# The end of six pipelined layers: the closing layer norm moved inside, and a PSUM bank for each piece of the last feed-forward

**Profile.** How to read it: one execution, slowest core, us unless ns; L and a number is a source line. 1 busy time by engine, 2 the same in 40 slices (tenths; PEclk the granted TensorE clock), 3 DMA queues, 4 the chain that set the end, 5 groups by cost and what they waited for, 6 DMA issues and landing times. The chain is left out here.

```text
span 1190.5 us, 45166 instructions
## 1 busy us (share of the span) xinstructions
PE 1088.7 (91%) x17822; PEld 873.8 (73%) x17822; DVE 912.1 (77%) x2068; ACT 827.8 (70%) x2261; POOL 606.1 (51%) x541
## 2 busy tenths in 40 slices
PE   7667999996899999999999999999999999999974
PEld 3544555554788888888888888888888888888853
DVE  4964877674888888888888888888888888888822
ACT  2115887772667777777787777787777778777753
POOL 3313743343655565556666556556556655556620
PEclk9787999998999999999999999999999999999986
DMA  3002000001443444334434454345443345334310
GB/s 99 1 1 99 1 1 0 0 0 42 121 112 97 128 130 114 101 101 130 123 101 118 108 137 106 96 113 135 127 103 100 104 134 129 106 99 113 86 35 18
DMA packets 159340, 103.23 MB, mean 87 GB/s; under 512 B 14080, under 2 KB 157568, under 8 KB 159296
## 3 DMA queue, kind: packets, MB, share of 16 engines
q1 hardware_dynamic: 159296, 102.64, 32.4%
HBM read 70.49 MB, written 25.82 MB: 81 GB/s over the span
## 5 line engine op out<-in xcount | busy, mean ns | idle before, releaser
L1234 POOL TENSOR_TENSOR la_qk<-la_qk,la_rn 128x512 f32<-128x512 f32 x192 | 200.2, 1043 | 262.6 <-ACT la_rn L1307 260.9
L1224 POOL TENSOR_TENSOR la_qk<-la_t 128x512 f32<-128x512 f32 x192 | 245.0, 1276 | 90.7 <-DVE la_t L1182 90.7
L1049 PE MATMUL psum<-la_Wqkv,la_xs 128*128 128x256 f32 x768 | 203.8, 388 | 26.4 <-DMA la_xs<-Z 14.8
L1181 DVE TENSOR_TENSOR la_t<-psum,la_tab 128x512 f32<-128x512 f32 x192 | 132.6, 690 | 71.5 <-PE psum L1049 69.1
L1049 PEld LDWEIGHTS psum<-la_Wqkv,la_xs 128*128 128x128 f32 x768 | 141.6, 191 | 56.4 <-issue 27.8
L1256 ACT COPY la_V<-psum 128x256 f32<-128x256 f32 x192 | 71.0, 370 | 110.2 <-PE psum L1054 109.5
L1190 DVE TENSOR_REDUCE la_sf<-la_sq 128x8 f32<-128x512 f32 x192 | 130.1, 678 | 15.1 <-ACT la_sq L1278 15.1
L1278 ACT ACTIVATE la_sq<-psum 128x512 f32<-128x512 f32 x192 | 114.1, 594 | 28.1 <-DVE la_t L1182 18.0
L1182 DVE TENSOR_TENSOR la_t<-psum,la_tab 128x512 f32<-128x512 f32 x192 | 130.7, 681 | 0.0
L1054 PEld LDWEIGHTS psum<-la_Wqkv,la_xs 128*128 128x128 f32 x768 | 116.9, 192 | 10.2
L1054 PE MATMUL psum<-la_Wqkv,la_xs 128*128 128x128 f32 x768 | 117.5, 276 | 0.0
(11 more groups left out here) (195 smaller groups left out, 2356.1 us busy)
## 6 DMA issues: line engine op xcount, KB each, us to landing
la_VW<-la_VD SPq DMA_DIRECT2D x384, 128.0 KB, 2.8
la_VD<-la_V SPq DMA_DIRECT2D x96, 256.0 KB, 2.1
la_Wqkv<-in_la_wqkv SPq DMA_DIRECT2D x48, 192.0 KB, 2.9
la_Wo<-in_la_wo SPq DMA_DIRECT2D x48, 64.0 KB, 2.4
la_W<-in_la_w SPq DMA_DIRECT2D x6, 341.0 KB, 3.1
la_xs<-Z SPq DMA_DIRECT2D x24, 64.0 KB, 1.9
la_xf<-Z SPq DMA_DIRECT2D x24, 64.0 KB, 2.0
la_xs<-Z SPq DMA_DIRECT2D x24, 63.8 KB, 2.0
```

Source lines behind the costliest of these rows:

```text
L1049: o = nc.tensor.matmul(ps[0][:, i * 2 * P:(i + 1) * 2 * P], xs[:, i * P:(i + 1) * P], Wqkv[:, p, 0:2 * P], start=True, stop=True)
L1181: nc.vector.tensor_tensor(t1[a][:, :], ps[0][:, :], tab[:, bass.ds(j // B * 2 * HALF, HALF)], ALU.mult).then_inc(s["t1"], 1)
L1224: nc.gpsimd.tensor_tensor(swap(qk[p % 4]), swap(t1[a]), swap(t2[a])[:, :, ::-1, :], ALU.add).then_inc(s["rot"], 1)
L1234: nc.gpsimd.tensor_tensor(heads(qk[p % 4][:, :]), heads(qk[p % 4][:, :]), bc(rn[a][:, :], LD), ALU.mult).then_inc(s["qk"], 1)
```

**Starting point.**

- time, median of 3 runs: 1188.52 us (1183.85 to 1191.09)
- the profiled execution's own time: 1192.25 us
- its span: 1190.5 us
- busy over the span: PE, DVE, ACT, POOL: 91%, 77%, 70%, 51%
- last attention residual (line 1202) starts: 1149.37 us
- store of the result issued (line 121) from: 1186.74 us

**Reference program.**

```python
x = layernorm(x + time_mix(x))
x = layernorm(x + cross_attention(x, ctx))
y = x
for i in range(6):
    y = attn_layer(shift_tokens(y), Wqkv[i], ..., Wo[i]) + y      # 16 heads of 64, windows of 32
    y = ffn_layer(shift_tokens(y), ln_g[i], ln_b[i], W1[i], b1[i], W2[i], b2[i]) + y
return layernorm(x + y)

def shift_tokens(t):         # the second 64 channels come from the token before
    a, s = split(t, 2, -1)
    return concatenate([a, pad(s, one token in front)[:, :-1]], -1)

def ffn_layer(x, g, b, W1, b1, W2, b2):
    xn = (x - mean(x)) / sqrt(var(x) + 1e-5) * g + b
    a, gate = split(xn @ W1 + b1, 2, -1)      # 341 wide each
    return a * gelu(gate) @ W2 + b2
```

**Change tried.** The two drain steps that held only feed-forward work become a hand-ordered `tail`. There the last batch's shifted copy is made by VectorE from `X` and not by two transfers; each inner piece has its own PSUM bank (1, 2, 3); GELU reads the gate from its bank with the bias in the activation, and one VectorE instruction adds the other half's bias and multiplies; GpSimd's and ScalarE's parts of the feed-forward's norm go to VectorE; the two last batches' output products have banks 6 and 5. The last layer norm is in the same block: batches 0 and 1 together, 512 columns wide, in slots 5 to 7 of the first drain step, batches 2 and 3 at the very end. The addition of the layers' input is split likewise. The store goes in three transfers.

```diff
-        layer_norm(nc, g, 2, g["Z"], g["X"], out=t["out"])
...
-        for p in range(PAIRS):
-            slot(STEPS + 1, p, lambda d: False, False, True, True)
-        for p in range(PAIRS):
-            slot(STEPS + 2, p, lambda d: False, False, False, True)
...
     sync:
-        shifted(xf, B - 1, s["xf_in"])
+        for i, cols in enumerate((early, *piece)):
+            sp.wait_ge(ln["normed"], LNS + i + 1)
+            sp.dma_start(t["out"][:, cols], X0[:, cols]).then_inc(ln["stored"], 16)
+        sp.wait_ge(ln["stored"], 48)
...
     tensor, at the end of a slot:
+            if not live(0) and p == 5:
+                pe.wait_ge(s["x0"], 2)
+                nc.tensor.matmul(ps[4][:, :], g["ones"][:, :], X[:, early], start=True, stop=True).then_inc(ln["mean"], 1)
+            if not live(0) and p == 7:
+                pe.wait_ge(ln["squared"], LNS + 1)
+                nc.tensor.matmul(ps[4][:, :], g["ones"][:, :], sq[0][:, :], start=True, stop=True).then_inc(ln["var"], 1)
+
+        def tail():
+            pe.wait_ge(s["xs0"], 4)
+            nc.tensor.matmul(ps[0][:, lane[0]], g["ones"][:, :], xf[:, :], start=True, stop=True).then_inc(s["mean"], 1)
+            pe.wait_ge(s["sqf"], STEPS)
+            nc.tensor.matmul(ps[0][:, lane[1]], g["ones"][:, :], sqf[:, :], start=True, stop=True).then_inc(s["var"], 1)
...
+            pe.wait_ge(s["xng"], STEPS)
+            for c, (f0, n) in enumerate(FC):
+                nc.tensor.matmul(ps[1 + c][0:n, lane[1]], W1[:, INNER + f0:INNER + f0 + n], xc[:, :], start=True, stop=True)
+                nc.tensor.matmul(ps[1 + c][0:n, lane[0]], W1[:, f0:f0 + n], xc[:, :], start=True, stop=True).then_inc(s["hg"], 1)
...
+            for c, (_, n) in enumerate(FC):
+                o = nc.tensor.matmul(ps[6][:, 0:T], W2[0:n, c, :], av[0:n, c, :], start=(c == 0), stop=(c == len(FC) - 1))
+            o.then_inc(s["w2"], 1)
+            for c, (_, n) in enumerate(FC):
+                _, cols, to = ends[c]
+                pe.wait_ge(s["hs"], STEPS + c)
+                o = nc.tensor.matmul(ps[5][:, 0:T], W2[0:n, c, :], to[0:n, cols], start=(c == 0), stop=(c == len(FC) - 1))
+            o.then_inc(s["w2"], 1)
...
     vector, at the start of a slot:
+            if not live(0) and p == 5:
+                dve.wait_ge(s["x2"], STEPS - 2)
+                nc.vector.tensor_tensor(X[:, early], X[:, early], X0[:, early], ALU.add).then_inc(s["x0"], 1)
+            if not live(0) and p == 6:
+                dve.wait_ge(ln["mean"], LNS + 1)
+                nc.vector.tensor_tensor(t1[0][:, :], X[:, early], ps[4][:, :], ALU.subtract).then_inc(ln["centred"], 1)
...
+        def tail():
+            last = piece[1].start
+            dve.wait_ge(s["x1"], STEPS)
+            nc.vector.tensor_scalar(xf[0:64, :], X[0:64, last:last + T], 1.0, None, ALU.mult).then_inc(s["xs0"], 1)
+            nc.vector.tensor_scalar(xf[64:P, 1:T], X[64:P, last:last + T - 1], 1.0, None, ALU.mult).then_inc(s["xs0"], 1)
...
+            nc.vector.scalar_tensor_tensor(xc[:, :], xc[:, :], vec[:, 6:7], sqf[:, :], ALU.mult, ALU.mult).then_inc(s["xn"], 1)
+            dve.wait_ge(s["xn"], STEPS)
+            nc.vector.tensor_scalar(xc[:, :], xc[:, :], vec[:, 7:8], None, ALU.add).then_inc(s["xng"], 1)
...
+            nc.vector.tensor_tensor(av[:, :, :], av[:, :, :], gt[:, :, :], ALU.mult).then_inc(s["hs"], 1)
+            for c, (_, n) in enumerate(FC):
+                gate, cols, to = ends[c]
+                dve.wait_ge(s["gelu"], STEPS + c)
+                nc.vector.scalar_tensor_tensor(to[0:n, cols], ps[1 + c][0:n, lane[0]], vec[0:n, c:c + 1], gate[0:n, cols], ALU.add, ALU.mult).then_inc(s["hs"], 1)
...
     scalar, at the end of a slot:
+            if not live(0) and p == 6:
+                act.wait_ge(ln["centred"], LNS + 1)
+                nc.scalar.activation(sq[0][:, :], t1[0][:, :], ACT.Square).then_inc(ln["squared"], 1)
+            if not live(0) and p == 7:
+                act.wait_ge(ln["var"], LNS + 1)
+                nc.scalar.activation(sq[0][:, :], ps[4][:, :], ACT.Ln, bias=eps[:, 0:1]).then_inc(ln["logvar"], 1)
+                act.wait_ge(ln["logvar"], LNS + 1)
+                nc.scalar.activation(sq[0][:, :], sq[0][:, :], ACT.Exp, scale=-0.5).then_inc(ln["rstd"], 1)
...
+            nc.scalar.preload_act_table_set(GELU)
+            act.wait_ge(s["gb"], 3 * (STEPS - 1))
+            nc.scalar.activation(gt[:, :, :], gt[:, :, :], ACT.Gelu).then_inc(s["gelu"], 1)
+            for c, (_, n) in enumerate(FC):
+                gate, cols, _ = ends[c]
+                act.wait_ge(s["hg"], 3 * (STEPS - 1) + c + 1)
+                nc.scalar.activation(gate[0:n, cols], ps[1 + c][0:n, lane[1]], ACT.Gelu, bias=vec[0:n, 3 + c:4 + c]).then_inc(s["gelu"], 1)
+            nc.scalar.preload_act_table_set(LN_EXP)
```

More of the change, by code:

```diff
@@ L72, in build, with layer_norm @@
             local_layers(nc, g, scope)
-        layer_norm(nc, g, 2, g["Z"], g["X"], out=t["out"])
-def layer_norm(nc, g, turn, src, dst, out=None):
+def layer_norm(nc, g, turn, src, dst):
     ps, s, before = g["ps"], g["ln"], turn * B
@@ L114, in _ @@
                 nc.scalar.activation(sq[:, col[c]], sq[:, col[c]], ACT.Exp, scale=-0.5).then_inc(s["rstd"], 1)
[L116 to L122, removed]
 def time_mix(nc, g, scope):
@@ L926, in local_layers @@
     half = [slice(h * LD, (h + 1) * LD) for h in range(2)]
+    ln, LNS = g["ln"], 2 * B
+    early, piece = slice(0, 2 * T), [slice(2 * T, 3 * T), slice(3 * T, 4 * T)]
+    lane = [slice(0, T), slice(T, 2 * T)]
+    ends = [(t2[0], lane[0], qk[0]), (t2[0], lane[1], qk[0]), (t2[1], lane[0], qk[1])]
     def run(eng, slot):
@@ L1025, in _ @@
         step(STEPS - 1, B - 1, nothing)
-        sp.wait_ge(s["x1"], STEPS)
-        shifted(xf, B - 1, s["xf_in"])
+        for i, cols in enumerate((early, *piece)):
+            sp.wait_ge(ln["normed"], LNS + i + 1)
+            sp.dma_start(t["out"][:, cols], X0[:, cols]).then_inc(ln["stored"], 16)
+        sp.wait_ge(ln["stored"], 48)
     @block.tensor
@@ new lines, in tail @@
+        def tail():
[3 more added lines that the diff above has]
+            nc.tensor.matmul(ps[0][:, lane[1]], g["ones"][:, :], sqf[:, :], start=True, stop=True).then_inc(s["var"], 1)
+            pe.wait_ge(s["w1_in"], 32 * DEPTH)
+            pe.wait_ge(s["xng"], STEPS)
+            for c, (f0, n) in enumerate(FC):
+                nc.tensor.matmul(ps[1 + c][0:n, lane[1]], W1[:, INNER + f0:INNER + f0 + n], xc[:, :], start=True, stop=True)
+                nc.tensor.matmul(ps[1 + c][0:n, lane[0]], W1[:, f0:f0 + n], xc[:, :], start=True, stop=True).then_inc(s["hg"], 1)
+            pe.wait_ge(s["w2_in"], 32 * DEPTH)
+            pe.wait_ge(s["gb"], 3 * (STEPS - 1))
+            pe.wait_ge(s["hs"], STEPS - 1)
+            for c, (_, n) in enumerate(FC):
[6 more added lines that the diff above has]
+            o.then_inc(s["w2"], 1)
+            for i, bank in enumerate((ps[7], ps[4])):
+                pe.wait_ge(s["x2"], STEPS - 1 + i)
+                nc.tensor.matmul(bank[:, lane[0]], g["ones"][:, :], X[:, piece[i]], start=True, stop=True).then_inc(ln["mean"], 1)
+            for i, bank in enumerate((ps[7], ps[4])):
+                pe.wait_ge(ln["squared"], LNS + i + 2)
+                nc.tensor.matmul(bank[:, lane[1]], g["ones"][:, :], sq[1][:, lane[i]], start=True, stop=True).then_inc(ln["var"], 1)
@@ L1146, in _ @@
         run(pe, slot)
+        tail()
     @block.vector
@@ L1202, in slot @@
                 nc.vector.tensor_tensor(X[:, bass.ds(off, T)], X[:, bass.ds(off, T)], ps[5][:, 0:T], ALU.add).then_inc(s["x1"], 1)
+        def tail():
[3 more added lines that the diff above has]
+            nc.vector.tensor_scalar(xf[64:P, 1:T], X[64:P, last:last + T - 1], 1.0, None, ALU.mult).then_inc(s["xs0"], 1)
+            dve.wait_ge(s["xs0"], 4)
+            for cols in piece:
+                nc.vector.tensor_tensor(X[:, cols], X[:, cols], X0[:, cols], ALU.add).then_inc(s["x0"], 1)
+            dve.wait_ge(s["mean"], STEPS)
+            nc.vector.tensor_tensor(xc[:, :], xf[:, :], ps[0][:, lane[0]], ALU.subtract).then_inc(s["xc"], 1)
+            dve.wait_ge(ln["rstd"], LNS + 1)
+            nc.vector.tensor_tensor(X0[:, early], t1[0][:, :], sq[0][:, :], ALU.mult).then_inc(ln["normed"], 1)
+            dve.wait_ge(s["rstd"], STEPS)
+            nc.vector.scalar_tensor_tensor(xc[:, :], xc[:, :], vec[:, 6:7], sqf[:, :], ALU.mult, ALU.mult).then_inc(s["xn"], 1)
+            dve.wait_ge(s["xn"], STEPS)
+            nc.vector.tensor_scalar(xc[:, :], xc[:, :], vec[:, 7:8], None, ALU.add).then_inc(s["xng"], 1)
+            dve.wait_ge(s["gelu"], STEPS - 1)
+            nc.vector.tensor_tensor(av[:, :, :], av[:, :, :], gt[:, :, :], ALU.mult).then_inc(s["hs"], 1)
[3 more added lines that the diff above has]
+                nc.vector.scalar_tensor_tensor(to[0:n, cols], ps[1 + c][0:n, lane[0]], vec[0:n, c:c + 1], gate[0:n, cols], ALU.add, ALU.mult).then_inc(s["hs"], 1)
```

(32 more changed lines are left out.)

**Outcome.** Run time went down by 1.5%.

| | before | after |
|---|---|---|
| time, median | 1188.62 us (1183.85 to 1191.09, 4 runs) | 1170.84 us (1165.73 to 1172.40, 4 runs) |
| span of the profiled execution | 1190.5 us | 1170.2 us |
| busy over the span: PE, DVE, ACT, POOL | 91%, 77%, 70%, 51% | 93%, 78%, 70%, 51% |

The ratio is 0.9848, with a 95% interval of 0.9803 to 0.9892: 1.1% to 2.0% faster.

What follows compares the result with a forecast made beforehand. One dependent chain, 40.7 us from the last attention residual to the store, was taken to bound the program's end. Terms of 1.7 - 3.9 - 8.4 - 5.2 = -15.8 us led from 1188.5 to about 1173 us, range 1168 to 1180.

Steps and rivals of the forecast that it cites:

- The early norm delays the last residual: Ahead of the last attention residual: the early norm's mean on TensorE and a 512-wide subtraction on VectorE add 1.7 us.
- From the residual to the first inner product: Last residual to first inner product: transfers, a table load and a wait go; 11.6 us becomes 7.7, so -3.9.
- From there to the last output product: First inner product to last output product's end: own banks keep TensorE nearly unbroken; 16.4 us becomes 8.0, so -8.4.
- Residual, norm and store: Program's closing part: a block boundary, the 1.23 us addition and half the norm leave; 12.7 us becomes 7.5, so -5.2.
- The rival that was feared: In the program's end, TensorE's clock stays at half: gain only 10 us, time 1178; within 1% had chance 0.21.
- The way to slower: In the loop, longer code moves fetches or waits by 1 us in each of 21 rounds: about 1194 us; chance 0.02.

**Why the prediction was right.**

The kernel takes 0.9848 of its time before (0.9803 to 0.9892), 1188.62 to 1170.84 us. The forecast was 1173 us, within 1168 to 1180. Its four terms came to 15.8 us and measured 18.6: the three gains were each forecast 0.7 to 0.9 us too small and the one cost 0.3 us too large.

**The main cause.** The dependent chain of the program's end got shorter. From the last maximum over attention scores to the end of the span it is 50.6 us before and 32.0 us after. With spare products that hold TensorE's clock up in both kernels it is 42.9 against 30.5 us, so 12.4 of the 18.6 us are waits and steps taken out of the chain, and 6.2 us are the clock, which rises because the waits are gone. The largest part found by putting one back is the gate's path: with the pieces evicted first and the GELU table loaded behind the last one, and all else as after, the stretch was 7.2 us longer, 4.4 by the wait and 2.7 by the clock of the products behind it. One bank for the three pieces cost 4.9 us, 3.0 of them waits and 1.9 clock. The norm in a block of its own cost 3.0 us, and the shifted copy by transfers 0.5. These can't be added up to an exact sum, since each also moves the clock. Not put back alone, and so known from the traces only, are the order of the table load and of the other batch's output product ahead of the inner products, and the norm's multiply and bias on VectorE.

**The early norm delays the last residual, +1.7 us forecast.** Measured +1.4: the stretch to the residual is 9.90 us before and 11.31 after, and 9.90 again with the norm in its own block. The mechanism was the one named: VectorE waits for the 512-column mean (it starts to subtract at 1148.07 us) and evicts the feed-forward's piece behind that, at 1148.67 us. It is a price that the early norm pays back: with it the closing part is 3.4 us shorter.

**From the residual to the first inner product, -3.9 us forecast.** Measured -4.8 (11.58 to 6.79 us). The forecast named three reasons: the table load ahead of the square, the wait for the other batch's output product and the two transfers of the shifted batch. The first two hold in the traces. From the start of the mean's product on TensorE to ScalarE's square it was 2.98 us before and is 1.19 after, without the table load in its way and at full clock. From the end of the norm's exponential to the first inner product it was 3.15 us with the other batch's output product between (2.93 us long), and is 1.05. Of these 2.1 us some 0.6 are a reason that the forecast didn't name, the norm's multiply and bias on VectorE: from the exponential's end to the ready input it took 1.50 us on GpSimd and ScalarE (1158.22 to 1159.72) and takes 0.90 (1155.22 to 1156.12). The third reason, the transfers, was worth little: with the copy by transfers put back alone this part was 0.4 us longer. The forecast gave the part 7.7 us without saying of what, so what made it 0.9 too long isn't known; it priced neither the move to VectorE nor the clock, which was 0.99 here in place of 0.62.

By the Trainium skill (page "TensorE: Matmul & The Clock Gate", section "What's actually happening") the array's default is the throttled rate, and activity releases it. The traces agree: the stretch to the first inner product has 0.62 of the clock in the kernel before, 1.00 with spare products in the same waits, and is 1.9 us shorter with them.

**From there to the last output product, -8.4 us forecast.** Measured -9.3 (16.39 to 7.05 us). The forecast of 8.0 us had two pieces at half clock, 2.2 us each, and the third piece and both output products at full. The clock did rise about there: the last pair of the second piece took 0.89 us and the pairs before it 1.06, and from the third piece on it was full. These three took 3.6 us as forecast, but the two pieces took 3.4 in place of 4.4. The term was made by adding durations that overlap: the second piece starts 1.84 us after the first, and with the norm in a block of its own, where all three pieces ran at half clock, they followed each other at 1.83, 1.71 and 1.71 us. The clock's rise within the second piece is only 0.1 us of it. The prediction named the banks and the unbroken TensorE as the reason, and gave the gate's chain behind the last piece no term of its own, though in the profile before it is TensorE's longest wait of the drain: 5.2 us, of which 1.0 are the evictions, 1.3 the table load, 0.8 the GELU and 2.0 GpSimd's multiply. Putting it back cost more than putting back one bank (7.2 against 4.9 us). So the term came out well by luck in part: it took TensorE's work as the whole length, which holds only if every such wait goes, and its largest cause was left out of the account.

By the Trainium skill (page "ScalarE: Activation LUTs", section "What ACT_TABLE_LOAD costs") a load of a table set takes about 1283 ns, and a drain of about 1380 ns comes on top at every switch to another set. The traces agree with the first and show nothing of the second. Before, the gate's eviction ends at 1170.69 us, the load runs from 1170.70 for 1.28 us, and the GELU begins at 1172.00: the switch costs 1.3 us here.

**Residual, norm and store, -5.2 us forecast.** Measured -5.9 (12.74 to 6.88 us); with the norm in a block of its own this part was 10.31 us, so about 3.4 us are the block boundary and the two batches taken out. Spare products in the kernel before made it 1.7 us shorter, so that much is the clock, which is 0.97 in place of 0.77; about 0.7 us are left for the 1.23 us addition, which is split and partly hidden.

**The rival that was feared**, a clock that stays at half (1178 us), did not come: the granted clock is 0.99 ahead of the pieces and 0.77 within them and the output products, at half only for the first two pieces. What the half clock still costs after is small: spare products that keep it full shorten the stretch by 1.5 us. The rival's price was also too high, by the same overlap: the part from the first inner product to the last output product was put at 12.4 us for half clock throughout, and the pieces at half clock (5.3 us, with the norm in its own block) and the output products at half clock (5.5 us, with the gate's path put back) come to an estimate of 10.7. **The way to slower**, a cost to the loop, doesn't show: from the first copy of the layers (286.9 and 287.1 us) to the last maximum it takes 853.0 us before and 851.1 after, and in kernels with the same loop 850.4 to 855.8, so a cost of 1 us in each of 21 rounds is ruled out, and a small one isn't.

**What to carry to other kernels.**

In the drain of a pipeline little is left to hide an instruction behind, so walk through it as one chain: load an activation table before the data come, apply bias and activation where the data are read from the bank, and give each piece a bank. (The first two were put back together here, so their shares are known from the trace alone.) When you price a run of products, go by their starts and not by the sum of their durations. A wait taken out of TensorE's stream can pay twice, once as the wait and once as the clock of the products behind it; to price the two apart, fill the waits with spare products, in both kernels. When executions differ by more than the effect sought, compare a stretch that begins at a fixed instruction near the change.

**What was not expected of the hardware.**

Spare products on TensorE, 59 of them with a result that nobody reads, made the kernel before faster by 0.6% to 1.1%: 50.6 to 42.9 us in the last stretch, with the clock at 1.00 in place of 0.50 to 0.62. And with a wait of 4.3 us on TensorE, the gate's path put back, the two output products behind it took 5.5 us in place of 2.8: the clock had fallen to half in the second piece and had not come back behind the wait, while without the wait it rises in that piece.
